# A recommender tower with one-hot lookups: 16-bit indices, a finer first chunk, later batches

## What was changed

The repeated indices become 16-bit integers. The first pair's pieces are cut at chunks 1, 3 and 5 instead of 2, 4 and 6, and all of its chunks are split, so that the plain fp32 products go, and with them the wait of the third pair's load for them. The low half of a first-pair piece is now made after the one-hot of the piece's first chunk. There are 12 warm-up products in place of 11. In the plan, batches 0 to 5 stand two or more chunks later, batches 14 and 15 behind parts of tile 1's layer 1, and the second tile's layer 2 and the third tile's bottom part are moved among the last fills.

```diff
-BOUNDS = [[0, 2, 4, 6, 8]] + [[0, m // 2, m] for m in CHUNKS[1:]]
+BOUNDS = [[0, 1, 3, 5, 8]] + [[0, m // 2, m] for m in CHUNKS[1:]]
...
-DIRECT = BOUNDS[0][1]
-FIRST_SPLIT = [1] + [0] * (GROUPS - 1)
-SPLITS_TO = [sum(PIECES[:g]) - sum(FIRST_SPLIT[:g]) for g in range(GROUPS + 1)]
-WARM_UP = 11
+SPLITS_TO = [sum(PIECES[:g]) for g in range(GROUPS + 1)]
+WARM_UP = 12
...
-        ids_bc = sb("ids_bc", [OH_P, IDS_BASE[GROUPS]], I32)
+        ids_bc = sb("ids_bc", [OH_P, IDS_BASE[GROUPS]], I16)
...
-                if g == 2:
-
-                    sp.wait_ge(s_one_hot_used, DIRECT)
...
-                if g == 0 and c == 0:
-                    pe.wait_ge(s_raw[0][0], 16 * len(ONE_HOT_GROUPS[0]))
-                elif c in BOUNDS[g]:
+                if c in BOUNDS[g]:
                     pe.wait_ge(s_lo, splits_done(g, BOUNDS[g].index(c)))
...
-                    if g == 0 and c < DIRECT:
-                        last = pe.matmul(oh_bank[0][e][:, :], lhsT=raw[:, 0, col:col + D],
-                                         rhs=one_hots(0, c, e).bitcast(F32), start=(c == 0), stop=False)
-                        continue
...
-                for h in range(FIRST_SPLIT[g], PIECES[g]):
+                for h in range(PIECES[g]):
...
-                if g == 0 and c + 1 in BOUNDS[0][1:-1]:
-                    split_lo(0, BOUNDS[0].index(c + 1))
+                if g == 0 and c in BOUNDS[0]:
+                    split_lo(0, BOUNDS[0].index(c))
...
-    return (lookup(0, 0, 6) + batches(0) + lookup(0, 6) + lookup(1, 0, 3) + batches(1) + lookup(1, 3) + batches(2)
-            + lookup(2, 0, 5) + batches(3) + lookup(2, 5) + lookup(3, 0, 2) + batches(4) + lookup(3, 2, 7) + batches(5)
-            + lookup(3, 7) + lookup(4, 0, 4) + batches(6) + lookup(4, 4, 7) + batches(7) + lookup(4, 7)
+    return (lookup(0) + batches(0) + lookup(1, 0, 4) + batches(1) + lookup(1, 4) + lookup(2, 0, 1) + batches(2)
+            + lookup(2, 1, 6) + batches(3) + lookup(2, 6) + lookup(3, 0, 3) + batches(4) + lookup(3, 3) + batches(5)
+            + lookup(4, 0, 4) + batches(6) + lookup(4, 4, 7) + batches(7) + lookup(4, 7)
...
-            + fill(5, 4) + batches(14) + layer_1(1, 0, 1) + batches(15) + layer_1(1, 2)
-            + fill(6, 0, 4) + layer_2(1, 0) + fill(6, 4) + bottom(2) + fill(7) + layer_2(1, 1)
-            + fill(8) + layer_2(1, 2, 3)
+            + fill(5, 4) + layer_1(1, 0, 1) + batches(14) + layer_1(1, 2) + batches(15) + bottom(2)
+            + fill(6, 0, 4) + layer_2(1, 0) + fill(6, 4) + layer_2(1, 1) + fill(7) + layer_2(1, 2)
+            + fill(8) + layer_2(1, 3)
             + layer_1(2) + bottom(3) + layer_2(2) + [("layer 2 bias",)] + layer_1(3) + layer_2(3))
...
-    ids_cols = [by_tile(ids[:, f:f + 1])[0, start:] for group, start in zip(ONE_HOT_GROUPS, OH_FROM) for f in group]
+    low_half = np.ascontiguousarray(ids).view(np.int16).reshape(B, F - 1, 2)[:, :, 0]
+    ids_cols = [by_tile(low_half[:, f:f + 1])[0, start:]
+                for group, start in zip(ONE_HOT_GROUPS, OH_FROM) for f in group]
```

More of the change, by code:

```diff
@@ L26 @@
 I32 = mybir.dt.int32
+I16 = mybir.dt.int16
 ACT = mybir.ActivationFunctionType
@@ L203, in splits_done @@
         def splits_done(g, h):
-            return SPLITS_TO[g] + h - FIRST_SPLIT[g] + 1
+            return SPLITS_TO[g] + h + 1
         def piece(t, g, h):
```

## The program it belongs to

```python
e = stack([tbl_f[ids[:, f]] for f in range(26)], axis=1)      # 512 x 26 x 128
all_emb = concatenate([bottom[:, None, :], e], axis=1)        # 512 x 27 x 128
gram = einsum('bfd,bgd->bfg', all_emb, all_emb)               # 512 x 27 x 27
h = concatenate([gram[:, triu_i, triu_j], bottom], axis=1)    # 512 x 479
h = maximum(h @ W_top1 + b_top1, 0)                           # 512 x 512
h = maximum(h @ W_top2 + b_top2, 0)                           # 512 x 256
y = h @ W_top3                                                # 512 x 1
```

## The kernel as it stood

| | before |
|---|---|
| time, median of 3 runs | 106.26 us (105.54 to 106.27) |
| time of the profiled execution | 106.3 us |
| its span | 104.5 us |
| PE busy | 97.3 us (93%) |
| DVE busy | 66.1 us (63%) |
| POOL busy | 60.8 us (58%) |
| ACT busy | 54.3 us (52%) |
| DMA | 18.20 MB, mean 174 GB/s |

### Profiler output for the unedited kernel

How to read it: one execution, slowest core, us unless ns; L and a number is a source line. 1 busy time by engine, 2 the same in 40 slices (tenths; PEclk the granted TensorE clock), 3 DMA queues, 4 the chain that set the end, 5 groups by cost and what they waited for, 6 DMA issues and landing times.

```text
span 104.5 us, 3340 instructions
## 1 busy us (share of the span) xinstructions
PE 97.3 (93%) x1474; PEld 80.5 (77%) x1474; DVE 66.1 (63%) x103; ACT 54.3 (52%) x68; POOL 60.8 (58%) x67
## 2 busy tenths in 40 slices
PE   4959999999999999999999999989999999899791
PEld 4934788888888888888878799778878967797780
DVE  0069999999999999989996643040653327432121
ACT  3124159995984985993353559340944926220020
POOL 3878777777777777878777777777773000002000
DMA  1999999996896795128992125332343322140100
GB/s 27 265 360 300 379 351 350 369 336 217 252 368 230 261 306 219 50 57 227 243 335 78 52 64 196 92 99 57 107 152 99 103 69 54 30 143 15 56 0 1
DMA packets 10967, 18.20 MB, mean 174 GB/s; under 512 B 2303, under 2 KB 5169, under 8 KB 10845
## 3 DMA queue, kind: packets, MB, share of 16 engines
q1 hardware_dynamic: 8489, 13.32, 39.3%
q0 software_dynamic: 1904, 3.87, 12.2%
q10 hardware_dynamic: 560, 0.81, 2.6%
HBM read 16.49 MB, written 1.50 MB: 172 GB/s over the span
## 4 chain that ended last, share of the span: by engine, by line
PE 80%; DMA 11%; DVE 5%; issue 2%; ACTq 0%; DVEq 0%; SPq 0%
PE bank L327 40%; PE bank L361 13%; PE bank L392 9%; PE bank L339 6%; PE bank L409 5%; DMA ids_bc<-ids_cols 5%; DMA gram_dump<-gram_sb 4%; PE bank L323 4%; PE bank L384 3%; DVE one_hot L509 3%; DMA z<-gram_dump 2%; DVE lo L497 1%; DVE gram_sb L518 0%; DVE pre_sb L541 0%; ACTq L477 0%
## 5 line engine op out<-in xcount | busy, mean ns | idle before, releaser
L297 POOL DMA_INDIRECT rows_sb<-tbl,ids_sb x58 | 59.3, 1022 | 18.6 <-issue 16.5
L509 DVE TENSOR_SCALAR one_hot<-ids_bc,row_no 128x1024 fp32r<-128x1024 int32 (+1 forms) x52 | 36.6, 748 | 7.9 <-DMA ids_bc<-ids_cols 6.1
L327 PE MATMUL bank<-one_hot,hi 128*128 128x512 f32 (+1 forms) x100 | 40.0, 400 | 0.1
L327 PE MATMUL bank<-one_hot,lo 128*128 128x512 f32 (+1 forms) x100 | 38.3, 383 | 0.0
L327 PEld LDWEIGHTS bank<-one_hot,hi 128*128 128x128 f32 x100 | 18.8, 188 | 4.0 <-DVE one_hot L509 0.4
L448 ACT ACTIVATE feat<-bank 128x512 f32<-128x512 f32 (+1 forms) x16 | 17.9, 1133 | 7.5 <-PE bank L339 7.4
L327 PEld LDWEIGHTS bank<-one_hot,lo 128*128 128x128 f32 x100 | 18.8, 188 | 3.5 <-issue 0.2
L518 DVE COPY gram_sb<-bank 32x432 f32<-32x432 f32 (+1 forms) x18 | 9.9, 550 | 15.7 <-PE bank L361 15.6
L433 ACT ACTIVATE hi<-raw 128x1024 fp32r<-128x1024 f32 (+2 forms) x13 | 13.1, 1051 | 9.0 <-DMA raw<-tbl 9.0
L456 ACT ACTIVATE gram_sb<-bank 32x432 f32<-32x432 f32 (+1 forms) x18 | 8.7, 483 | 14.0 <-PE bank L361 13.9
L361 PEld LDWEIGHTS bank<-feat 128*27 128x27 f32 x1024 | 11.4, 104 | 5.7 <-issue 4.0
(11 more groups left out here) (24 smaller groups left out, 36.1 us busy)
## 6 DMA issues: line engine op xcount, KB each, us to landing
raw<-tbl SPq DMA_DIRECT2D x12, 256.0 KB, 5.8
raw<-tbl SPq DMA_DIRECT2D x8, 320.0 KB, 5.2
ids_bc<-ids_cols SPq DMA_DIRECT2D x4, 512.0 KB, 4.7
gram_dump<-gram_sb SPq DMA_DIRECT2D x4, 364.5 KB
raw<-tbl SPq DMA_DIRECT2D x8, 128.0 KB, 4.3
rows_sb<-tbl,ids_sb POOLq DMA_INDIRECT x58, 4.3
w1p_sb<-w_pairs SPq DMA_DIRECT2D x1, 756.0 KB
ids_bc<-ids_cols ACTq DMA_DIRECT2D x1, 512.0 KB, 4.8
```

The source lines that it names most:

```text
L297: pool.indirect_dma_start(out=rows_sb[:, q % ROWS_RING, k, :], out_offset=None, in_=tables[GATHERED[s]][:, :], in_offset=bass.IndirectOffs ...
L327: last = pe.matmul(oh_bank[g % 2][e][:, OH_FROM[g]:], lhsT=part[:, g % 2, col:col + D], rhs=one_hots(g, c, e), start=(c == 0 and part is h ...
L509: dve.tensor_scalar(one_hots(g, c, 0, tabs), ids_bc[:, IDS_BASE[g]:IDS_BASE[g + 1]], row_no[CHUNKS[g]][:, c:c + 1], None, ALU.is_equal).th ...
```

## On the chip

Run time went up by 2.0%.

The kernel became slower: 108.13 us in the median of 10 runs (106.89 to 108.44) against 106.26 us before (104.75 to 108.53), a ratio of 1.0195 with a 95% interval of 1.0137 to 1.0252. Medians here take in all runs; a ratio compares the fast runs of either kernel alone, so it need not be the quotient of the medians.

A forecast was written before the change was run, and what follows sets the result against it. TensorE and VectorE nearly tied through the lookups, then TensorE binding: VectorE's -1.2, +0.6 and -0.7 give -1.3 us; +0.5 for the layer-2 step and 0.2 gained from hidden waits make -1.0, thus 105.2 us, range 104.1 to 106.4.

The forecast's parts named there:

- the new order of the plan: After the lookups, where TensorE binds: 0.5 us for one more layer-2 step, with some 0.2 us gained from hidden waits.
- the lookups were to end 1.3 us earlier: VectorE's sum through the lookups: -1.2 us start, +0.6 us low halves, -0.7 us vanished waits for TensorE, thus -1.3 us.
- a layer-2 step ahead of the last gram fill: Plan's end: one more layer-2 step there, 0.70 us for its pair less overlap, adds 0.5 us.
- waits hidden by the later batches: Plan: batches placed later hide waits, which gains some 0.2 us.
- 16-bit indices leave a one-hot's pace alone: VectorE's lookups: a one-hot stays at 0.71 us, since its output stays 32-bit and its column count the same.
- The feared fall to twice that time: Way to slower: one-hots at some 1.3 us, 52 costing about 25 us, time some 130 us; slower by over 1%: 0.10.
- -1.2 us for VectorE's start: Lookups' start: half the index bytes and a half-size first table piece make the first transfer land 1.2 us earlier.
- The growth of the low halves: VectorE, group 0: low halves go from three two-chunk passes to eight chunks, estimated at 2.7 us, 0.6 more.
- VectorE's waits for TensorE in the lookups: Lookups: VectorE's small waits for TensorE, such as 0.40 us at 46.48, vanish, gaining 0.7 us.
- the twelfth warm-up product ends before the first lookup can start: Start of TensorE's work: the added warm-up product is over before the first lookup can start.
- TensorE's 1.8 us: Lookups: splitting all chunks removes plain fp32 products, so TensorE loses 1.8 us of work but can't keep all of it.

## Afterwards

### Why the prediction was wrong

The forecast was 105.2 us, 1% faster; the change measured 108.13 us, 2% slower than 106.26. Two steps of it failed: the new order of the plan was to cost 0.3 us and cost 1.3 to 1.9 us, and the lookups were to end 1.3 us earlier and did not.

**The main cause of the slowdown is the new order at the end of the plan.** With the old order put back there, and all else of the change kept, the kernel took 106.63 us, 1.0020 times the kernel before (0.9947 to 1.0092), against 1.0195 (1.0137 to 1.0252) with the new one. The fastest of ten runs took 105.03 us with the old order and 106.89 us with the new one. The forecast had charged the new order 0.5 us for a layer-2 step ahead of the last gram fill, less 0.2 us for waits hidden by later batches. By the ratios it cost some 1.9 us (1.0195 less 1.0020); put alone into the kernel before it cost some 1.3 us, from four runs whose interval (0.9924 to 1.0328) includes no difference.

In the profiles the stretch that the order changes, from the end of the sixth gram fill to the end of the last, took 11.10 us against 9.48 us before; over all profiles it took 9.45 to 10.00 us with the old order and 10.85 to 11.60 us with the new one or most of it. Four intervals add up to 1.65 us, against these 1.62 us: the layer-2 step, 0.63 us; 0.20 us in which TensorE waits for batch 15's copy; 0.67 us of idle time in tile 1's layer 1, where the next block of TensorE's program had not arrived; and 0.15 us more (0.56 against 0.41) of such idle time in the last fill. They are readings of single profiles and not measured shares. The step that failed is the sign of "waits hidden by the later batches": the order opened waits of some 1.0 us instead. The layer-2 step itself was sized about right (0.63 us for 0.5).

Which of the parts weighs most in the median stays open. With the layer-2 step alone put back the kernel took 107.74 us, because the last fill then waited for its bank, and with batch 14 alone put back it took 107.44 us, with the gap moved into the batch; both intervals overlap the changed kernel's.

**The gain expected in the lookups did not come.** The forecast was that the end of the lookups moves 1.3 us earlier; it moved 0.26 us later in the profile, which is within what profiles of one kind differ. With the plan's old end, so that the early part stands alone, the ratio was 1.0020, where the forecast gain would have made it 0.988.

- That 16-bit indices leave a one-hot's pace alone was right: 0.71 us each before and after. The Trainium skill, "VectorE: DVE Perf Modes", section "What auto-detection actually checks", says that one doubled rate wants every tensor 16-bit, another a single source and a destination in SBUF, and the fourfold rate both; the unchanged 0.71 us with a 32-bit output agrees. The feared fall to twice that time, the forecast's way to a slower kernel, did not happen. Its price had been put too low, at 25 us: 52 one-hots at 0.6 us more each are some 31 us.
- That the first one-hot starts some 1.2 us earlier was right too: 4.93 us against 6.08. But the step "-1.2 us for VectorE's start" failed, because the next piece of the tables had not landed: its high half came at 7.27 us, VectorE idled 1.25 us, and the third one-hot started 0.18 us later than before. This landing is not the only thing in the way. In the profile of the kernel with batch 14 put back the piece came 1.15 us sooner and the third one-hot started at 7.40 us, but VectorE then idled 0.82 us for the next pair's high half, and the first gram fill started at 53.63 us, against 53.75 us in the kernel before.
- The growth of the low halves by 0.6 us was sized about right: they took 0.42, 0.69, 0.67 and 0.95 us, together 2.73 us for an estimate of 2.7, against 2.04 us before.
- The forecast took off 0.7 us for VectorE's waits for TensorE in the lookups. They did not vanish: waits of 0.45 and 0.40 us stand in the profile after, where 0.17, 0.17 and 0.40 us stood before.
- That the twelfth warm-up product ends before the first lookup can start did not hold: the first one-hot and the first low half were done at 6.02 us, and the first lookup product followed the warm-up at 6.67 us. It cost nothing in this profile, since TensorE then waited 0.66 us for the second low half.
- So TensorE's 1.8 us were spent in waiting. With VectorE relieved of the first two pairs' low halves, and TensorE's work the same, TensorE was 1.34 us earlier at the third of the gathered batches, which shows that VectorE bound there. Of that lead 0.59 us went at the sixth, where the wait for gathered rows rose from 0.25 to 0.84 us. With the plan's old end TensorE also waited 0.60 us for the rows of batch 14, the fifteenth. Had the lookups ended sooner, the gathers would probably have taken a part of it.

The gap of 0.76 us in the first gram fill near 56 us was in no term of the forecast. It came with an instruction packet that went at 54.1 us, behind the weights' load. With the weights held 2 us longer the gap was 1.83 us; in a run where the packet went ahead of them, at 48.2 us, there was none. The gap stands in the profiles of the changed kernel, of the one with the layer-2 step put back and of the one with batch 14 put back, and not in that with the whole old order, where the packet went at 51.4 us. So its share in the median is not known, and up to 0.76 us of what the old order gave back may be this gap's.

### What to carry to other kernels

Taking work from one of two nearly tied engines gives little until the other, and the transfers that feed it, move too: look for the next wait behind the one that is removed (here the second table piece, then VectorE, then the gathers), before the saving enters a sum. A step that is moved to hide a wait may have been hiding another one where it stood, so ask what will wait there once it is gone. Where a program is long and its instructions short, idle time that the profile puts down to "issue" can be a late block of the program, and any edit ahead moves it.

### What was not expected of the hardware

- TensorE can run out of program: gaps of 0.35 to 1.83 us at fixed counts of its records, 256 or a multiple apart, behind or within stretches where 64 products and their weight loads take some 0.7 us. In all 17 such gaps a 16 KB packet of the instruction queue ended 1.29 to 1.57 us before work went on. In the changed kernel one such packet went at 54.1 us and not at 46.9 us, with 1.8 MB of weights issued from 45.8 us; that it waits behind such bulk loads is inferred from these times.
- Gathers issued around the weights' load landed late: 6.7 us after their issue in the kernel before, 7.7 and 7.8 us in the changed one, and 7.78 us for the one that TensorE waited for without the low halves, against medians of 4.3, 4.1 and 3.9 us in the same profiles.
- In that last profile TensorE stood idle for 3.01 us, and the granted clock fell to its lower level (0.50 of full, 1.2 GHz, in the stretch from 51.2 to 56 us); 512-column products then came 0.43 us apart instead of 0.23 us. With the weights held, the clock fell to the same level behind the gap of 1.83 us. The stretch without the low halves, in the columns of the table by windows:

```profile
51.20:56.00 4.80, 4.80 (x13) 3.74 (x13) 2.73 (x3) 0.68 (x1) 3.75 (x4) 0.50 0.52 162
```

The columns are the stretch's start and end, the length, busy time and count on PE, weight loads, DVE, ACT and POOL, then the granted clock, the DMA share and GB/s.
